# A macaron block on one core: new places for chains, rows, Gram products, scaling and loads, and the row sums on VectorE

## The chip, the core and the metric

The kernel runs on one core of a Trainium2 chip. The core has TensorE (PE in the profile, its weight loads PEld), VectorE (DVE), ScalarE (ACT), GpSimd (POOL) and SyncE (SP), which here only issues DMAs. Each engine runs its own instructions in the order written and waits at semaphores; there is no scheduler. The metric is the device time of one execution in microseconds (us), the median of several runs.

## What is computed

```python
x = x + 0.5 * ffn(layernorm(x), w_fc, w_proj)   # bitlinear, gelu, bitlinear
x = x + attn(layernorm(x), W, b)
x = x + 0.5 * ffn(layernorm(x), w_fc, w_proj)

def bitlinear(x, w):      # layer norm, then weights of -1, 0, 1 times one scale
    xn = layer_norm(x)
    return einsum('bsd,od->bso', absmax_quant(xn), ternarize(w))

def attn(x, W, b):        # norms and sum run over the sequence
    q, k, v = split(x @ W + b, 3)
    qn, kn = q / norm(q, axis=1), k / norm(k, axis=1)
    return qn * sum(kn * v, axis=1)
```

x is 2 x 2048 rows of 512 floats, w_fc is 2048 x 512, w_proj 512 x 2048, W 512 x 1536.

## The kernel before, in words

**Tiles and steps.** The 4096 rows are eight tiles of 512 rows, each four units of 128. Each tile passes the feed-forward block twice, so there are 16 tiles of work, n = 0 to 15; tiles 0 to 7 are the first pass, 8 to 15 the second. A tile is 16 steps, s = 0 to 15. Every engine's program is a loop over n and s. TensorE multiplies in step s by the first weights (`fc`) and, six steps late (LAG), by the second (`proj`); ScalarE (gelu and high half) and VectorE (low half) treat a quarter of the hidden values three steps late (DELAY), and SP turns it by a DMA transpose (`turn_g`) for `proj`.

**The first product** is done from tile 1 on with seven block products in place of eight (Strassen-Winograd). Four steps form a group G. VectorE must seed a bank between them: `seed_c12` (L1076) stands in steps 3, 7, 11 and 15, and the next group's first product on TensorE (L567) waits for it; `make_c22` (L1082) stands in steps 0, 4, 8 and 12.

**The rows.** The layer norm of a tile's rows is made in two pairs of units, K = 2n for the first pair of tile n + 1 and K = 2n - 1 for the second pair of tile n. Of each: VectorE takes statistics (`stats_F`, L1005), GpSimd makes scale and bias from them (`rows_F`, 14 tiny instructions, L407 to L421), VectorE scales (`row_F`, L1062), GpSimd makes four sums and differences of row halves (`sum_rows`, L468, L470, L471, L473, 128x256 each), ScalarE makes high halves (`high_F`, L833), VectorE low halves in three pieces (`low_F`, L1068), and SP turns them (`turn_x`, L305). TensorE needs pair 2n - 1 at step 8 of tile n and pair 2n at step 0 of tile n + 1.

**Finished units.** `post` on GpSimd (15 tiny instructions, L442 to L454) makes the scale cP and the bias nmc of a pair from sums of gelu. VectorE adds the bias row (`post_rows`, L1096), then the product from TensorE's bank A (`post_product`, L1105). `proj` may write a bank again when x_sub tells that it was read.

**Attention.** In tiles 1 to 8 the rows of tile n - 1 are scaled again (`rows_A` on GpSimd, `row_A` on VectorE, L1052), split in halves (L824, L1040), and TensorE adds them to a Gram matrix in four products (`gram`, L635), which VectorE stores (`gram_add`). When a batch is full, `quad` (steps of tiles 5 and 6, and of 9 and 10) takes norms and sums from it; GpSimd halves its diagonal blocks for that (L490, `GD`) and loads rows of W (`load_row`). In tiles 7 to 14 `q_product` (L654) multiplies a tile by the scaled query weights U, and `q_add_rows` (L1135 to L1139) adds the result. U is made in tiles 2 and 3 (`column_max`, `scaled`, `turn_U`).

**What sets the order** is these lists of steps:

```python
Q_AT = (2, 5, 8, 11)
G_AT = (13, 14, 15)
U_AT = ((2, 15), (3, 3), (3, 7), (3, 11))
```

**Tile 0** has VectorE also make the ternary weights (`ternary_f`, `ternary_p`, L1372 and L1374) and the weight blocks (`make_blocks`, L1285 to L1292). X holds raw weights in rows that are not loaded yet; `load_x` (GpSimd's queue, 512 KB each) brings two units, `load_WT` 512 KB of W.

## Time and profile before

| | before |
|---|---|
| median of 3 runs | 1105.36 us (1104.8 to 1106.36) |
| the profiled execution | 1105.39 us |
| its span from first to last instruction | 1103.6 us |
| PE busy | 1034.4 us (94%) |
| DVE busy | 748.2 us (68%) |
| ACT busy | 743.5 us (67%) |
| POOL busy | 470.4 us (43%) |
| mean granted clock of TensorE | 0.988 |

The span is the time between the first and the last instruction of the profile, and 1.8 us lie around it. Busy is the time in which an engine runs instructions that compute. A wait is given with what ended it. The granted clock is a share of full speed.

### The profile page before, as it was taken

How to read it: one execution, taken by the hardware profiler on the slowest of the kernel's cores; microseconds unless marked ns; L12 is line 12 of the kernel's file. 1: busy time of each engine (PE TensorE's matmuls, PEld its weight loads, DVE VectorE, ACT ScalarE, POOL GpSimd, SP SyncE). 2: the span in 40 equal slices, each digit the busy share in tenths (PEclk: the TensorE clock that was granted, in tenths of full speed). 3: DMA queues.
4: the chain of work that ended last, by engine and by line, in shares of the span. 5: the costliest groups of instructions: out<-in, count | busy, mean ns of one | idle time of the engine just before them, and what ended most of it. 6: DMA issues, size and time to landing. Idle time of an engine off the chain costs nothing.

```text
span 1103.6 us, 16706 instructions
## 1 busy us (share of the span) xinstructions
PE 1034.4 (94%) x5204; PEld 483.6 (44%) x5204; DVE 748.2 (68%) x1240; ACT 743.5 (67%) x1634; POOL 470.4 (43%) x1174
## 2 busy tenths in 40 slices
PE   2986899898999799999999999999999999999998
PEld 1432344443444344444454444455444444444443
DVE  7985758767675576778767774775776766655643
ACT  6753758576776555669667585565777768675774
POOL 0246746345364643533634354333434343444411
PEclk9998999999999899999999999999999999999999
DMA  9663675598765575565655747567677676675764
GB/s 342 134 101 76 128 158 110 103 167 133 143 110 98 100 149 107 114 114 102 105 101 91 147 92 144 124 135 134 120 129 142 122 138 116 129 144 108 130 123 105
DMA packets 437000, 139.79 MB, mean 127 GB/s; under 512 B 425904, under 2 KB 425904, under 8 KB 436400
## 3 DMA queue, kind: packets, MB, share of 16 engines
q1 hardware_dynamic: 430848, 123.00, 59.4%
q0 software_dynamic: 4512, 15.73, 5.0%
q8 instruction: 41, 0.67, 0.2%
q14 instruction: 47, 0.39, 0.1%
q10 hardware_dynamic: 1552, 0.01, 0.1%
HBM read 25.17 MB, written 8.39 MB: 30 GB/s over the span
## 4 chain that ended last, share of the span: by engine, by line
PE 61%; DVE 13%; POOL 9%; issue 7%; ACT 5%; DMA 4%; SPq 1%; ACTq 0%; DVEq 0%; POOLq 0%
PE A L618 24%; PE H L567 13%; PE S L654 7%; PE HY L567 6%; PE S L635 3%; PE HG L567 3%; DVE scratch L1088 2%; PE SQ L729 2%; DMA X<-x 2%; PE SQ L635 1%; DMA scratch<-scratch 1%; ACT scratch L872 1%; DVE st L1005 1%; DVE X L1096 1%; DVE scratch L1068 1%
## 5 line engine op out<-in xcount | busy, mean ns | idle before, releaser
L618 PE MATMUL A<-wp,scratch 128*128 128x512 fp8e4 x1984 | 468.2, 379 | 8.9 <-DMA scratch<-scratch 8.1
L618 PEld LDWEIGHTS A<-wp,scratch 128*128 128x128 f16 x1984 | 193.4, 98 | 245.2 <-DMA scratch<-scratch 12.2
L1088 DVE SCALAR_TENSOR_TENSOR scratch<-scratch,kap 128x512 f16<-128x512 f32 x256 | 198.6, 778 | 118.1 <-ACT scratch L865 117.1
L567 PE MATMUL H<-wf,xT 128*128 128x512 fp8e4 x960 | 230.9, 383 | 21.8 <-DVE HG L1076 19.6
L865 ACT ACTIVATE scratch<-scratch,kap 128x512 f16<-128x512 f32 x256 | 184.8, 722 | 8.3
L872 ACT ACTIVATE scratch<-scratch 128x512 fp8e4<-128x512 f32 x256 | 157.4, 615 | 0.0
L567 PEld LDWEIGHTS H<-wf,xT 128*128 128x128 f16 x960 | 92.4, 98 | 136.5 <-DVE HG L1076 26.0
L857 ACT ACTIVATE scratch<-scratch,hscale 128x512 f32<-128x512 f32 x60 | 43.2, 720 | 129.3 <-DVE scratch L1082 129.3
L567 PE MATMUL HY<-wf,xT 128*128 128x512 fp8e4 x480 | 123.7, 380 | 0.0
L407 POOL TENSOR_TENSOR pF<-st 128x2 f32<-128x2 f32 x30 | 16.0, 532 | 209.8 <-DVE st L1005 209.8
L857 ACT ACTIVATE scratch<-H,hscale 128x512 f32<-128x512 f32 x76 | 51.7, 680 | 66.7 <-PE H L567 60.7
L857 ACT ACTIVATE scratch<-HY,hscale 128x512 f32<-128x512 f32 x60 | 41.0, 684 | 73.8 <-PE HY L567 73.8
L654 PE MATMUL S<-U,qT 128*128 128x512 f16 x384 | 88.1, 379 | 0.0
L1082 DVE TENSOR_TENSOR scratch<-H,E 128x512 f32<-128x512 f32 x60 | 41.3, 689 | 47.0 <-PE H L567 46.9
L833 ACT ACTIVATE scratch<-scratch 128x512 f16<-128x512 f32 (+1 forms) x90 | 61.7, 686 | 16.4 <-DVE scratch L1062 13.1
L1068 DVE TENSOR_TENSOR scratch<-scratch 128x512 f16<-128x512 f32 (+1 forms) x90 | 70.7, 785 | 3.0 <-ACT scratch L833 3.0
L567 PEld LDWEIGHTS HY<-wf,xT 128*128 128x128 f16 x480 | 47.2, 98 | 56.3 <-issue 1.7
L442 POOL TENSOR_TENSOR g_half<-g_tot 128x8 f32<-128x8 f32 x32 | 8.1, 253 | 147.6 <-ACT scratch L872 147.5
L468 POOL TENSOR_TENSOR scratch<-scratch 128x256 f32<-128x256 f32 x30 | 24.0, 802 | 94.7 <-DVE scratch L1062 94.6
L1096 DVE SCALAR_TENSOR_TENSOR X<-Tsum,nmc,X 128x512 f32<-128x512 f32 x64 | 45.2, 747 | 28.1 <-POOL nmc L454 27.9
L857 ACT ACTIVATE scratch<-HG,hscale 128x512 f32<-128x512 f32 x60 | 41.0, 683 | 32.6 <-PE HG L567 32.6
L567 PE MATMUL HG<-wf,xT 128*128 128x512 fp8e4 x240 | 61.6, 379 | 0.0
(246 smaller groups left out, 1470.5 us busy)
## 6 DMA issues: line engine op xcount, KB each, us to landing
out<-X SPq DMA_DIRECT2D x32, 256.0 KB, 2.6
X<-x POOLq DMA_DIRECT2D x14, 512.0 KB, 5.1
X<-wfT SPq DMA_DIRECT2D x4, 1024.0 KB, 10.3
scratch<-scratch SPq DMA_TRANSPOSE x256, 3.3
qT<-WT POOLq DMA_DIRECT2D x12, 256.0 KB, 3.6
Gacc<-WT POOLq DMA_DIRECT2D x12, 256.0 KB, 3.4
X<-wpT SPq DMA_DIRECT2D x2, 1024.0 KB, 16.2
scratch<-wpT SPq DMA_DIRECT2D x2, 1024.0 KB, 16.3
```

What stands on the lines that cost most here:

```text
L567: last = nc.tensor.matmul(dst[:], xT_block(G // 2, rows, h, c), wf[:, G % 2, block, c, :], start=start and c == 0 and h == 0, stop=False, ...
L618: last = nc.tensor.matmul(A_of(u)[:], GT[:, Q % T_RING, 4 * h + f, :], wp[:, 4 * j + f, :], start=(first and f == 0 and h == 0), stop=(las ...
L635: last = nc.tensor.matmul(g[:, 0:w], hlA[:, l, s, m * P:(m + 1) * P], hlA[:, r, s, m * P:m * P + w], start=(s == 0 and i == 0), stop=(s == ...
L654: last = nc.tensor.matmul(S0[:], qT[:, DC * l + c, s * P:(s + 1) * P], U[:, 0, r, c, :], start=(c == 0 and i == 0), stop=(c == DC - 1 and ...
L833: nc.scalar.activation(hl_part(i, 0), fv[:, at:at + w], ACT.Copy).then_inc(ln_hi["F"], 1)
L857: nc.scalar.activation(gf[:, Q % G_RING, :], src, ACT.Gelu, scale=hscale[:, 0:1], accum_out=g_sum[:, n % 2, i, j:j + 1]).then_inc(gelu_don ...
L865: nc.scalar.activation(GP[:, Q % P_RING, 0:D], gf[:, Q % G_RING, :], ACT.Copy, scale=kap[:, 0:1]).then_inc(hi_done, 1)
L872: nc.scalar.activation(dump, gf[:, Q % G_RING, :], ACT.Square, saturate=False, accum_out=g_sq[:, n % 2, i, j:j + 1]).then_inc(sq_done, 1)
L1068: V.tensor_tensor(hl_part(i, 1), fv[:, at:at + w], hl_part(i, 0), ALU.subtract).then_inc(ln_lo["F"], 1)
L1082: V.tensor_tensor(gf[:, Q % G_RING, :], H[G % 2][:], E5[:], ALU.add).then_inc(c22_made, 1)
L1088: V.scalar_tensor_tensor(g[:, D:2 * D], gf[:, Q % G_RING, :], kap[:, 0:1], g[:, 0:D], ALU.mult, ALU.subtract).then_inc(lo_done, 1)
L1096: V.scalar_tensor_tensor(X[:, row, :], Tsum[:], nmc[:, i:i + 1], X[:, row, :], ALU.mult, ALU.add).then_inc(x_pre, 1)
```

## The change

The numbers of steps change, and with them what stands where:

- VectorE makes the four sums of a pair (`sum_rows`), one step behind `row_F`: steps 1 and 9. GpSimd no longer does.
- A pair's statistics come earlier: steps 2 and 10 (4 and 12 in tiles 7 to 14; 4 and 10 in tile 0), where they stood in steps 6 and 13. The pieces of pair 2n - 1 are made and turned in steps 2, 4, 5 and not in 2, 3, 4.
- The product is added before the bias row. The bank is free with the first of the two (a_read), and the rows are done with the second.
- `rows_A` is split into two pairs; the first stands at the head of GpSimd's tile. `row_A` goes from steps 8 and 10 to 4 and 9 in tiles 2 to 6 (9 and 11 in tile 1, 8 and 10 in tiles 7 and 8). The Gram products go from steps 13, 14, 15, 15 to 12, 13, 14, 15 in tiles 2 to 6.
- `q_product` goes to steps 0, 2, 7, 10 and its additions to 1, 3, 8, 11.
- Both loads of x for tile n + 2 stand at the head of GpSimd's tile n, and all four loads of W behind them in tile 1. `GD` goes from the head of GpSimd's tile to its end.
- `column_max` is in four parts, and U is scaled in tile 3 alone.

```diff
-        Q_AT = (2, 5, 8, 11)
-        G_AT = (13, 14, 15)
-        U_AT = ((2, 15), (3, 3), (3, 7), (3, 11))
+        Q_AT = (0, 2, 7, 10)
+        Q_ADD = (1, 3, 8, 11)
+        Q_ROW, Q_LOW = (1, 2, 5, 6), (2, 3, 6, 7)
+        U_HIGH, U_LOW, U_TURN = (2, 7, 11, 13), (3, 9, 13, 14), (4, 10, 14, 15)
...
+                if n == 1:
+                    self.row, self.high, self.low = (9, 11), (10, 12), (11, 13)
+                    self.gram, self.add = (14, 14, 15, 15), (15, 15, 16, 16)
+                elif n < NT - 1:
+                    self.row, self.high, self.low = (4, 9), (6, 10), (7, 11)
+                    self.gram, self.add = (12, 13, 14, 15), (13, 14, 15, 16)
+                else:
+                    self.row, self.high, self.low = (8, 10), (9, 11), (10, 12)
+                    self.gram, self.add = (13, 14, 15, 15), (14, 15, 16, 16)
...
             def tile(n, gram, nxt):
-                sum_rows(2 * n - 1)
+                o, r = quad_of(n, 0)
+                if n < NT - 2:
+                    if n == NT - 4:
+                        pool.wait_ge(u_lo, 8)
+                    load_x(2 * (n + 2))
+                    load_x(2 * (n + 2) + 1)
+                if n == 1:
+                    for c in range(4):
+                        load_WT(c)
                 if n == 1:
                     post(0)
-                o, r = quad_of(n, 0)
+                elif gram:
+                    rows_A(n - 1, 0, 2)
...
                 post(2 * n - 1)
                 if r == 0:
                     pool.wait_ge(g_lo, DC * (o + 1))
-                    for h in range(2):
-                        for c in range(DC):
-                            last = nc.gpsimd.tensor_scalar(GD[o][:, h, c, :], GH[o][:, h, c, c * P:(c + 1) * P],
-                                                           0.5, None, ALU.mult)
-                    last.then_inc(gd_ready, 1)
...
             load_x(4)
+            load_x(5)
             rows_F(1)
-            sum_rows(0)
+            rows_F(2)
...
+            def sum_rows(K):
+
+                dve.wait_ge(ln_v["F"], SUB + 2 * K + 2)
+                dve.wait_ge(ln_lo["F"], SUB + 3 * K)
+                V.tensor_tensor(row_half(S1), row_half(S3), row_half(A22), ALU.add).then_inc(x_summed, 1)
+                dve.wait_ge(x_summed, 4 * K + 1)
+                V.tensor_tensor(row_half(S3), row_half(A11), row_half(S3), ALU.subtract).then_inc(x_summed, 1)
+                V.tensor_tensor(row_half(S2), row_half(S1), row_half(A11), ALU.subtract).then_inc(x_summed, 1)
+                dve.wait_ge(x_summed, 4 * K + 3)
+                V.tensor_tensor(row_half(S4), row_half(A12), row_half(S2), ALU.subtract).then_inc(x_summed, 1)
...
+            def finished(n, s):
+
+                if n == 1:
+                    for i in {4: (0,), 5: (1, 2), 6: (3,)}.get(s, ()):
+                        post_product(0, i)
+                    for i in {5: (0,), 6: (1, 2, 3)}.get(s, ()):
+                        post_row(0, i)
+                elif s in (5, 6):
+                    post_product(n - 1, s - 3)
+                    post_row(n - 1, s - 3)
+                if s in (13, 14):
+                    post_product(n, s - 13)
+                if s == 15:
+                    post_row(n, 0)
+                    post_row(n, 1)
...
-                    if n == 1 and s == 0:
-                        make_blocks(1, 1)
-                    if n == 1 and s == 2:
-                        post_rows(0, 0)
...
-                    if s in (2, 3, 4):
-                        low_F(2 * n - 1, s - 2)
+                    if s == 1:
+                        sum_rows(2 * n - 1)
+                    if n == 1 and s == 1:
+                        make_blocks(1, 1)
+                    if s in (2, 4, 5):
+                        low_F(2 * n - 1, (2, 4, 5).index(s))
```

**VectorE at the head of tile 1.** L1449 / L1480 is the copy of the column sums that ends tile 0, L1291 and L1292 / L1315 and L1316 are weight blocks, L1062 is `row_F`, L1096 the bias rows, L1076 / L1087 the seed. Before:

```order
L1449 COPY Tsum<-HG 128x512
L1291 TENSOR_TENSOR wf<-wf 128x1024
L1292 TENSOR_TENSOR wf<-wf 128x1024
L1062 TENSOR_SCALAR scratch<-X,rf,nbF 128x512 x2
L1096 SCALAR_TENSOR_TENSOR X<-Tsum,nmc,X 128x512 x2
L1068 TENSOR_TENSOR scratch<-scratch 128x512
L1076 TENSOR_TENSOR HG<-H,E 128x512
```

After:

```order
L1480 COPY Tsum<-HG 128x512
L1062 TENSOR_SCALAR scratch<-X,rf,nbF 128x512 x2
L1069 TENSOR_TENSOR scratch<-scratch 128x256
L1071 TENSOR_TENSOR scratch<-scratch 128x256
L1072 TENSOR_TENSOR scratch<-scratch 128x256
L1074 TENSOR_TENSOR scratch<-scratch 128x256
L1315 TENSOR_TENSOR wf<-wf 128x1024
L1316 TENSOR_TENSOR wf<-wf 128x1024
L1079 TENSOR_TENSOR scratch<-scratch 128x512
L1005 BN_STATS st<-X 128x6 x2
L1087 TENSOR_TENSOR HG<-H,E 128x512
```

No bias row, which waits for GpSimd's nmc, stands ahead of the seed any more; four sums and two statistics do.

**GpSimd in tile 5**, from the end of `post` (nmc) to the next `rows_F` (pF). muT is the halved diagonal, qT<-WT rows of W, X<-x a load of x. Before:

```order
L454 TENSOR_TENSOR nmc<-pP,cP 128x2
L490 TENSOR_SCALAR muT<-scratch 128x128 x8
L531 DMA qT<-WT 128x512 x2
L386 DMA X<-x 128x2x512
L407 TENSOR_TENSOR pF<-st 128x2
```

After:

```order
L473 TENSOR_TENSOR nmc<-pP,cP 128x2
L534 DMA qT<-WT 128x512 x2
L425 TENSOR_TENSOR pF<-st 128x2
```

The eight halvings went to the tile's end and the load of x to its head.

**VectorE in tile 3, steps 7 to 10.** L1052 is `row_A`, L1040 its low half, L1476 / L1509 the low half of U. Before:

```order
L1076 TENSOR_TENSOR HG<-H,E 128x512
L1476 SCALAR_TENSOR_TENSOR scratch<-X,raS,scratch 128x512 x2
L1088 SCALAR_TENSOR_TENSOR scratch<-scratch,kap 128x512
L1082 TENSOR_TENSOR scratch<-H,E 128x512
L1062 TENSOR_SCALAR scratch<-X,rf,nbF 128x512 x2
L1052 TENSOR_SCALAR scratch<-X,rA,nbA 128x512 x2
L1088 SCALAR_TENSOR_TENSOR scratch<-scratch,kap 128x512 x2
L1068 TENSOR_TENSOR scratch<-scratch 128x512
L1040 TENSOR_TENSOR scratch<-scratch 128x512 x2
L1052 TENSOR_SCALAR scratch<-X,rA,nbA 128x512 x2
```

After:

```order
L1087 TENSOR_TENSOR HG<-H,E 128x512
L1040 TENSOR_TENSOR scratch<-scratch 128x512 x2
L1099 SCALAR_TENSOR_TENSOR scratch<-scratch,kap 128x512
L1093 TENSOR_TENSOR scratch<-H,E 128x512
L1062 TENSOR_SCALAR scratch<-X,rf,nbF 128x512 x2
L1099 SCALAR_TENSOR_TENSOR scratch<-scratch,kap 128x512
L1509 SCALAR_TENSOR_TENSOR scratch<-X,raS,scratch 128x512 x2
L1069 TENSOR_TENSOR scratch<-scratch 128x256
L1071 TENSOR_TENSOR scratch<-scratch 128x256
L1072 TENSOR_TENSOR scratch<-scratch 128x256
L1074 TENSOR_TENSOR scratch<-scratch 128x256
L1052 TENSOR_SCALAR scratch<-X,rA,nbA 128x512 x2
```

The first pair of `row_A` left step 8 for step 4, and the four sums stand in step 9 ahead of the second.

## Rows read from the trace of the kernel before

**Rows 1.** Windows: length, busy us (instructions) of PE, PEld, DVE, ACT, POOL, clock, DMA.

```profile
0.00:79.00 79.00, 56.27 (x260) 25.13 (x260) 66.35 (x83) 53.99 (x107) 18.72 (x35) 0.96 0.71 195
79.00:151.00 72.00, 58.19 (x275) 26.62 (x276) 47.87 (x71) 37.83 (x83) 45.63 (x111) 0.93 0.60 125
151.00:340.00 189.00, 177.69 (x891) 82.44 (x889) 132.71 (x214) 135.17 (x302) 90.98 (x234) 1.00 0.70 125
340.00:419.00 79.00, 72.30 (x431) 35.23 (x429) 48.95 (x97) 46.12 (x106) 39.54 (x92) 0.96 0.58 114
419.00:493.00 74.00, 70.55 (x410) 36.44 (x409) 53.82 (x118) 47.77 (x104) 32.98 (x84) 1.00 0.55 112
493.00:1034.00 541.00, 535.00 (x2652) 248.83 (x2650) 367.20 (x615) 376.51 (x827) 226.20 (x567) 1.00 0.66 123
```

**Rows 2.** PE's waits: releaser, us in total, times, longest.

```profile
PE H L567 <- DVE HG L1076: 19.6, 7, 10.7
PE A L618 <- DMA scratch<-scratch: 8.1, 7, 2.9
```

**Rows 3.** Timeline of PE in tile 1: start, us, instruction [idle before, releaser].

```profile
100.34 3.60 PE L567 MATMUL H<-wf,xT 128*128 128x512 fp8e4 x8 [10.71 <-DVE HG L1076]
```

**Rows 4.** Timeline of DVE from tile 0 to tile 1's first seed.

```profile
65.10 1.21 DVE L1068 TENSOR_TENSOR scratch<-scratch 128x512 f16<-128x512 f32 x1
...
88.54 1.00 DVE L1062 TENSOR_SCALAR scratch<-X,rf,nbF 128x512 f32<-128x512 f32 x2 [2.62 <-POOL nbF L421]
97.66 1.42 DVE L1096 SCALAR_TENSOR_TENSOR X<-Tsum,nmc,X 128x512 f32<-128x512 f32 x2 [8.12 <-POOL nmc L454]
...
99.59 0.69 DVE L1076 TENSOR_TENSOR HG<-H,E 128x512 f32<-128x512 f32 x1
```

**Rows 5.** Timeline of POOL there: the first instruction of `rows_F`.

```profile
79.30 1.76 POOL L407 TENSOR_TENSOR pF<-st 128x2 f32<-128x2 f32 x1 [8.53 <-DVE st L1005]
```

**Rows 6.** Groups by line and shape: count, busy us, mean ns, idle before.

```profile
L471 POOL TENSOR_TENSOR scratch<-scratch 128x256 f32<-128x256 f32 x30 | 27.7, 925 | 0.0
L1145 DVE TENSOR_TENSOR scratch<-Gacc,scratch 128x256 f16<-128x256 f32 x2 | 0.9, 426 | 2.7 <-ACT scratch L880 2.7
```

**Rows 7.** Timeline of POOL, DVE and PE in tile 5.

```profile
357.62 5.42 POOL L490 TENSOR_SCALAR muT<-scratch 128x128 f16<-128x128 f16 x8
...
370.19 1.29 DVE L1005 BATCH_NORM_STATS2 st<-X 128x6 f32<-128x512 f32 x2 [5.83 <-DMA X<-x]
...
373.39 3.59 PE L567 MATMUL H<-wf,xT 128*128 128x512 fp8e4 x8 [5.96 <-DVE HG L1076]
```

**Rows 8.** Timeline of DVE and PE in tile 3.

```profile
233.86 0.94 DVE L1068 TENSOR_TENSOR scratch<-scratch 128x768 f16<-128x768 f32 x1
...
250.14 1.69 DVE L1052 TENSOR_SCALAR scratch<-X,rA,nbA 128x512 f32<-128x512 f32 x2 [3.08 <-POOL nbA L421]
...
241.97 1.90 PE L567 MATMUL H<-wf,xT 128*128 128x512 fp8e4 x8
...
256.29 1.90 PE L618 MATMUL A<-wp,scratch 128*128 128x512 fp8e4 x8 [2.92 <-DMA scratch<-scratch]
258.17 1.90 PE L567 MATMUL H<-wf,xT 128*128 128x512 fp8e4 x8
...
266.80 2.75 PE L635 MATMUL S<-scratch 128*128 128x512 f16 x12 [1.55 <-issue]
```

**Rows 9.** DMA issues, whole span, then 262 to 272 us: count, us to landing.

```profile
scratch<-scratch SPq DMA_TRANSPOSE x256, 3.3
xT<-scratch SPq DMA_TRANSPOSE x90, 3.7
...
scratch<-scratch SPq DMA_TRANSPOSE x2, 7.3
```

**Rows 10.** Timeline of DVE and PE from tile 13 to 14.

```profile
962.27 0.95 DVE L1068 TENSOR_TENSOR scratch<-scratch 128x768 f16<-128x768 f32 x1
...
972.06 1.02 PE L567 MATMUL H<-wf,xT 128*128 128x512 fp8e4 x4 [0.81 <-DMA xT<-scratch]
```

More of the change, by code:

```diff
@@ L347, in _ @@
                         store(SUB * (n - 1) + s - 5)
[L348 to L350 removed]
+                    if n > NT and s in (1, 2):
+                        store(SUB * (n - 1) + s - 1)
                     if n == 0:
@@ L527, in tile @@
                     load_row(o, 1, 2 * DC + 2, 6)
+                    for h in range(2):
+                        for c in range(DC):
+                            last = nc.gpsimd.tensor_scalar(GD[o][:, h, c, :], GH[o][:, h, c, c * P:(c + 1) * P],
+                                                           0.5, None, ALU.mult)
+                    last.then_inc(gd_ready, 1)
             def load_row(o, slot, block, terms):
@@ L1362, in tile @@
                         hidden(*divmod(STEPS * n + s - DELAY, STEPS))
-                    if with_gram and s == 15:
-                        gram_add(n, 2)
-                        gram_add(n, 3)
+                    if with_gram and s == STEPS - 1:
+                        for m_ in range(DC):
+                            if Attention(n).add[m_] == STEPS:
+                                gram_add(n, m_)
             def ternary(j, src, dst, low, done):
@@ L1480, in _ @@
             dve.wait_ge(tsum_saved, 1)
-            tile(1, True, False, True)
-            for n in (2, 3):
-                tile(n, True, False, True, lambda b, n=n: scaled(n, b))
             def quad_rows(o):
@@ L1489, in quad_rows @@
                 dve.wait_ge(s_saved, 2 * (o + 1))
-            for n in range(4, 2 * NT):
-                tile(n, n <= NT, NT - 1 <= n < 2 * NT - 1, n < 2 * NT - 1, next_q=n < 2 * NT - 2)
+            for n in range(1, 2 * NT):
+                tile(n, n <= NT, NT - 1 <= n < 2 * NT - 1, n < 2 * NT - 1,
+                     {2: column_scale, U_TILE: scaled}.get(n), n < 2 * NT - 2)
                 if n == NT - 2:
```

196 lines of the change are left out of this document (86 added, 110 removed).

## The prediction

> **What bounds the kernel now.** I first read the windows [rows 1]. From 493 to 1034 us TensorE is busy for 535.0 of 541 us, so in half of the kernel only 6.0 us could be won, whatever the other engines do. Before that the shares differ: from 79 to 151 us it is busy 58.2 of 72, so 13.8 us idle; from 151 to 340 us 11.3 idle; from 340 to 419 us 6.7; from 419 to 493 us 3.5. The stretch up to 79 us has 22.7 idle, most of it the first loads and the ternary weights, which the change does not touch, and some 5 us lie behind the last product. So 41.3 us of TensorE's idle time between 79 and 1034 us are in reach (13.8 + 11.3 + 6.7 + 3.5 + 6.0). A little more is lost at the lower clock: the granted clock is 0.93 and 0.96 in the two windows with the long idle stretches. VectorE is busy 68% and never more than 73% in a window: 53.8 of 74 us from 419 to 493 us. So it is late by its order, not for want of time.
>
> Then I read who ends TensorE's waits [rows 2]: VectorE's seed of a bank ends 19.6 us in 7 waits, one of them 10.7 us long, and the transposes of hidden values 8.1 us in 7 waits. The timelines around the longest ones say why VectorE or a transpose is late, and there the change is to be priced.
>
> **Part 1: the head of tile 1.** TensorE sits idle 10.71 us and starts at 100.34 us, when the seed is made [rows 3]. The seed (99.59 us) stands behind the bias rows, which waited 8.12 us for GpSimd's nmc, and these behind `row_F` (88.54 us), which waited 2.62 us for GpSimd's scale and bias [rows 4]. GpSimd began that chain at 79.30 us, since the statistics in step 13 came only then [rows 5]. Both waits go: the statistics stand three steps earlier, so that the chain of some 9 us (79.30 to 88.5) is over before `row_F` is reached, and no bias row stands ahead of the seed.
>
> What is late next is VectorE's own work. It was free for `row_F` at 88.54 - 2.62 = 85.9 us. To that come the four sums of tile 0's pair, and the two weight blocks behind it (2.4 us by the fp8 block instructions of 1.22 us each) go to after `row_F`. A sum is 128x256; VectorE's nearest instruction of that size with two inputs takes 426 ns, against 925 ns for the slowest of the four on GpSimd [rows 6]. Four of them, with two waits for an own result of 0.1 us, less some overlap, are 1.7 us. GpSimd also issues one load more (0.8 us) ahead of the chain that VectorE waits for in tile 0. So `row_F` starts at 85.9 + 1.7 - 2.4 + 0.8 = 86.0 us. Behind it: 1.0 for `row_F`, 1.7 sums, 2.4 blocks, 0.6 low half, 1.3 statistics, 0.7 seed; the seed is made at 93.7 us instead of 100.3, a gain of 6.6 us.
>
> TensorE's idle stretch shrinks to 2 to 4 us, since its first product of this tile also starts some 2 us later (its last transposed piece stands behind the sums and the earlier statistics of tile 0). I expect that the clock then stays up. Before, the granted clock was 0.93 in this window [rows 1], and the eight matmuls behind the idle stretch took 3.60 us [rows 3] where the same eight take 1.90 at full clock [rows 8]: 1.7 us, and about 2.0 with what follows. Two more idle stretches of the tile, together 3.0 us, belong to the late `rows_A` and go in most part: 2.4. From this I take 1.0 off, for the six loads that now stand together at about 77 to 82 us, beside the transposes that start tile 1. Part 1: 6.6 + 2.0 + 2.4 - 1.0 = 10 us. The bounds are 4 us (clock still falls, transposes late) and 14 us (the whole 13.8 us).
>
> By the Trainium skill, page "DMA: Bandwidth & Descriptors", section "Issuing engines are not separate DMA queues", loads issued by GpSimd run on the same 16 DMA engines as SP's transposes, so a group of loads holds these up. The trace bears it out: two transposes of hidden values beside one 512 KB load took 7.3 us to land where the median is 3.3 us [rows 9]. Moving six loads together is where that rule speaks against the change; with 4 us on the first product, twice over, part 1 would be 3 us and the result 1084 us.
>
> **Part 2: tiles 2 to 4 (151 to 340 us, 11.3 us idle).** In tile 3 VectorE reaches `row_A` in step 8 and waits 3.08 us for GpSimd, since the statistics of the tile's last units come in step 6; the low half of a quarter is 3 us late with it, its transpose lands late, and TensorE waits 2.92 us [rows 8]. The same stands in tiles 2 and 4 with 1.3 and 0.8 us. After the change the first pair's statistics are in step 1 and its rows in step 4, the second's in steps 6 and 9: GpSimd has three steps of at least 3.3 us for a chain of some 4 us. I take 5 us of some 5.5. The Gram products wait in addition, 1.55 us in tile 3 [rows 8], some 5.5 us in three tiles, for low halves and for a bank to be read. They are spread over four steps and no bias row waits ahead of them: 3 us. Part 2: 8 us, bounds 3 and 11.
>
> **Part 3: tile 5 (340 to 419 us).** GpSimd halves eight blocks for 5.42 us before it issues a load of x, VectorE waits 5.83 us for that load with its statistics, the seed is behind them, and TensorE waits 5.96 us [rows 7]. Now the load stands two tiles ahead and the halvings at the tile's end, where their reader is four steps away: 5.4 us against 4 x 4.6 (a tile of 74 us in 16 steps). All 6.0 us go, and with them the lower clock: again 3.59 us for eight matmuls that should take 1.90, so 2.0 us. Part 3: 8 us, bounds 6 and 8.6.
>
> **Part 4: the rest.** From 419 to 493 us 1.9 of the 3.5 us wait for the quad's own terms, which don't move: 1 us. From 493 to 1034 us: 3 of 6.0 us, mostly late seeds and one or two late transposes, as at 972.06 us, where TensorE waited 0.81 us [rows 10]: the last piece (962.27 us) stood behind an addition of q and two bias rows in step 12, and has neither ahead of it now. Together 4 us, bounds 0 and 7.
>
> **Part 5: what is new.** VectorE gets 30 x 1.7 = 51 us of sums, and is then some 72% busy; it lies beside TensorE's work as long as a step on VectorE stays below TensorE's. I counted the fullest steps of the new order (a bank added, three bias rows, two statistics, a low half): 4.6 us in tile 1 and 3.5 us elsewhere, against 3.3 to 4.6 us. GpSimd loses some 100 us, which it does not need. The second new thing is the last piece of pair 2n - 1, made in step 5, not 4. In tile 3 it was made at 234.8 us [rows 8], landed 3.7 us later [rows 9] at about 238.6 (issue a little behind), and TensorE needed it at 242.8 us, halfway through the eight matmuls of 241.97 us. That is 4.3 us to spare, and a step is (258.17 - 241.97 - 2.92) / 4 = 3.3 us [rows 8]. So 1.0 us is left. I charge 2 us for both, bounds 0 and 16.
>
> One rule of the Trainium skill bears on the sums: page "SBUF — State Buffer", section "SBUF: two separate sides", says that a VectorE instruction with two SBUF inputs and a GpSimd one that reads SBUF exclude each other for their whole length. The trace agrees where the two meet: a low half takes 1.21 us at 65.10 us, beside GpSimd's last sum [rows 4], and 0.68 alone. By that rule VectorE gets back up to 0.5 us per pair, and GpSimd's tiny chains are held up instead; the result would be 1 us lower.
>
> **The sum.** 10 + 8 + 8 + 4 - 2 = 28 us from the profiled execution of 1105.39 us: 1077 us. That execution stands at the median of the three runs, 1105.36, so nothing is to be carried over.
>
> **The rivals.**
> - All goes: the 41.3 us of idle time except some 4, and 4 us of clock, with no new wait: about 1063 us. For it speaks that TensorE's late tiles already run without idle time; against it that every wait removed shows the one behind it.
> - The last pieces of pairs 2n - 1 come late. Only 1.0 us is left, and the pieces share the DMA engines with two loads at each tile's head. If 14 pairs are late by 1.1 us more than charged, 15 us: 1092 us.
> - Slower: VectorE is the bound by its order. If the sums in steps 1 and 9 stand ahead of work that TensorE waits for, each pair costs TensorE part of its 1.7 us plus what queues behind. It decides from 28 / 30 = 0.9 us per pair on; at 1.1 us per pair above the gains, 33 us: 1077 + 33 = 1110 us. Against it: the seeds come two steps behind each group of sums, and in tiles 11 to 15 VectorE waits for TensorE more than it makes it wait.
> - Nothing much happens: the seed is held at 100 us by another wait, in that case GpSimd's `post`, which still runs behind six load issues, and the small gains are spent on the new waits: 1105 us.
>
> **How the numbers follow.** The forecast, 1077 us, gets 0.66 and covers 1067 to 1087. All goes 0.09, late pieces 0.13, slower 0.07, nothing 0.05. The range that leaves out 2 in 10 reaches from 1064 to 1092 us. A measurement tells this kernel from no change from about 0.2% on, 2.2 us. Faster by more than that: 0.66 + 0.09 + 0.13 = 0.88; within 0.05; slower 0.07.
>
> **What would show it.** Right: the idle stretch at 100 us is below 4 us and the windows' clock is 1.00 from 79 to 420 us; VectorE has no wait for nbA in front of `row_A`, nor for a load of x behind tile 0; the seed of tile 1 stands at 92 to 95 us; the window that was 151 to 340 us is shorter by 6 to 10 us; the window behind it that was 541 us is 536 to 540. Wrong: waits of TensorE for xT or for transposes of hidden values that sum to over 12 us; a new wait of a seed for own sums; VectorE busy over 85% in a tile; a low clock in tile 1.

## The result, and the profile after

| | before | after |
|---|---|---|
| median of 4 runs each | 1105.08 us | 1069.74 us (1068.32 to 1071.49) |
| the profiled execution | 1105.39 us | 1068.32 us |
| its span | 1103.6 us | 1066.5 us |

The ratio is 0.9679, with a 95% interval from 0.9662 to 0.9696: 35.3 us less between the medians. The forecast was 1077 us, so 28 of these 35 us; the range held the time. Between the two profiled executions, in which the parts are counted below, it is 37.1 us.

The page of the profile after begins so (busy us, share of the span, instructions):

```profile
PE 1029.5 (97%) x5204; PEld 485.7 (46%) x5204; DVE 777.8 (73%) x1362; ACT 742.9 (70%) x1634; POOL 434.4 (41%) x1124
```

TensorE is busy 4.9 us less than before and idle 32.2 us less. The windows, which answer to [rows 1] (length, busy us of PE, PEld, DVE, ACT, POOL, clock, DMA share, GB/s), cut at the same places of the program as far as whole microseconds allow:

```profile
80.00:140.00 60.00, 56.17 (x275) 26.18 (x276) 47.48 (x77) 37.27 (x83) 38.96 (x95) 1.00 0.85 165
140.00:316.00 176.00, 175.91 (x893) 83.50 (x891) 136.90 (x240) 135.16 (x302) 91.88 (x240) 1.00 0.70 134
316.00:389.00 73.00, 70.24 (x429) 34.79 (x427) 50.04 (x105) 46.12 (x106) 36.71 (x92) 1.00 0.56 109
389.00:462.00 73.00, 69.91 (x409) 36.58 (x408) 54.46 (x126) 46.55 (x103) 31.69 (x85) 1.00 0.55 105
462.00:996.00 534.00, 532.96 (x2649) 249.37 (x2647) 387.83 (x679) 377.12 (x826) 198.59 (x525) 1.00 0.67 124
```

Tile 1 still has 3.8 us of idle time, tiles 2 to 4 none, tiles 5 and 6 about 3 us each, and the long stretch behind them 1.0 us where it had 6.0. The clock is 1.00 in every window. TensorE's waits, which answer to [rows 2] (releaser, us, times, longest):

```profile
PE H L570 <- DVE HG L1087: 3.3, 3, 1.9
PE SQ L621 <- DMA scratch<-scratch: 3.2, 1, 3.2
PE SQ L740 <- DVE scratch L1216: 2.6, 1, 2.6
```

The seeds' 19.6 us became 3.3, and of seven late transposes of hidden values one is left. The head of tile 1, on VectorE and on TensorE, answers to [rows 3, 4] (start, us, instruction, idle before and its releaser):

```profile
83.45 1.26 DVE L1062 TENSOR_SCALAR scratch<-X,rf,nbF 128x512 f32<-128x512 f32 x2
84.75 0.43 DVE L1069 TENSOR_TENSOR scratch<-scratch 128x256 f32<-128x256 f32 x1
...
86.35 1.22 DVE L1315 TENSOR_TENSOR wf<-wf 128x1024 fp8e4<-128x1024 fp8e4 x1
...
90.42 0.68 DVE L1087 TENSOR_TENSOR HG<-H,E 128x512 f32<-128x512 f32 x1
```

```profile
91.16 1.90 PE L570 MATMUL H<-wf,xT 128*128 128x512 fp8e4 x8 [0.52 <-DVE HG L1087]
...
99.67 1.67 PE L621 MATMUL SQ<-wp,scratch 128*128 128x512 fp8e4 x7 [3.16 <-DMA scratch<-scratch]
```

`row_F` has no wait any more, the seed is made at 91.1 us (forecast 93.7), and the eight matmuls behind it take 1.90 us and not 3.60. What is new is the 3.16 us for a transpose.

**The signs that the prediction named.** VectorE has no wait for nbA, and none for a load of x behind tile 0; the idle stretches near 100 us are below 4 us; the clock is 1.00 from 80 to 462 us in this execution. Three signs missed, all to the better side: the seed is made before 92 us, the stretch of tiles 2 to 4 is 13.1 us shorter and not 6 to 10, and tiles 7 to 14 take 534.3 us and not 536 to 540. Two of the signs of being wrong did appear in part: a seed of tile 5 is late behind VectorE's own sums (below), and in a repetition of the same kernel the clock falls in tile 1.

For the experiments one table is used throughout. It gives the time from one product of TensorE (the last of the old group, at a tile's start) to the same product of the next tile, in us, from the profiled execution of each kernel. The repetition of the changed kernel tells how far such numbers agree: 1.6 us in tile 1, 1.5 in tiles 7 to 14, under 1 us elsewhere. Ratios are to the kernel before, run beside each.

| kernel | median | tile 1 | 2 to 4 | 5 | 6 | 7 to 14 |
|---|---|---|---|---|---|---|
| before | 1105.1 | 72.2 | 189.1 | 78.6 | 73.9 | 540.5 |
| changed | 1069.7 | 60.2 | 176.0 | 72.6 | 73.0 | 534.3 |
| changed, repeated | 1070.9 | 61.8 | 176.0 | 73.3 | 73.1 | 535.8 |
| changed, sums on GpSimd | 1076.7 | 66.0 | 176.0 | 70.9 | 74.2 | 535.8 |
| changed, attention old | 1071.8 | 60.2 | 180.3 | 72.4 | 71.5 | 534.0 |
| changed, bias rows ahead | 1086.2 | 64.0 | 183.5 | 73.6 | 75.4 | 541.9 |
| changed, W loads later | 1067.0 | 57.8 | 176.0 | 73.3 | 74.6 | 535.7 |
| changed, last piece later | 1074.8 | 60.7 | 177.4 | 73.0 | 74.6 | 536.0 |
| changed, sums twice | 1082.2 | 61.0 | 179.8 | 74.0 | 75.9 | 536.8 |
| before, sums on VectorE | 1099.8 | 68.1 | 188.4 | 78.7 | 72.9 | 540.6 |
| before, loads and halvings | 1099.0 | 75.7 | 188.9 | 71.5 | 71.7 | 539.2 |
| and statistics | 1097.0 | 73.1 | 190.3 | 71.5 | 71.5 | 540.0 |
| and bias rows behind | 1088.8 | 67.4 | 184.8 | 72.3 | 71.5 | 540.5 |
| faster version | 1063.4 | 57.8 | 176.0 | 71.2 | 71.5 | 535.5 |

### The profile page after: what moved, and what is told of

It is laid out like the page before. It is cut to its first block, busy times and chain, and to the rows that moved or that the text cites. A ratio compares the mean times of both kernels' runs of the same rounds, so it can differ in the third digit from the quotient of the medians.

```text
span 1066.5 us, 16810 instructions
## 1 busy us (share of the span) xinstructions
PE 1029.5 (97%) x5204; PEld 485.7 (46%) x5204; DVE 777.8 (73%) x1362; ACT 742.9 (70%) x1634; POOL 434.4 (41%) x1124
## 4 chain that ended last, share of the span: by engine, by line
PE 81%; DVE 6%; POOL 3%; issue 3%; ACT 3%; DMA 3%; SPq 0%; ACTq 0%; POOLq 0%; DVEq 0%
PE A L621 34%; PE H L570 17%; PE HY L570 9%; PE S L657 8%; PE HG L570 4%; PE S L638 3%; PE SQ L732 2%; PE SQ L638 1%; DMA scratch<-scratch 1%; DVE scratch L1099 1%; DVE SB L1403 1%; PE H L562 1%; PE SQ L744 1%; DVE wp L1405 1%; ACT scratch L875 1%
## 5 line engine op out<-in xcount | busy, mean ns | idle before, releaser
L1099 DVE SCALAR_TENSOR_TENSOR scratch<-scratch,kap 128x512 f16<-128x512 f32 x256 | 190.8, 746 | 107.1 <-ACT scratch L868 105.9
L570 PE MATMUL H<-wf,xT 128*128 128x512 fp8e4 x960 | 227.1, 379 | 4.0 <-DVE HG L1087 3.3
L657 PEld LDWEIGHTS S<-U,qT 128*128 128x128 f16 x384 | 37.5, 98 | 45.8 <-issue 0.7
L1107 DVE SCALAR_TENSOR_TENSOR X<-A,cP,X 128x512 f32<-128x512 f32 x60 | 44.8, 747 | 17.8 <-POOL nmc L473 14.8
L425 POOL TENSOR_TENSOR pA<-stA 128x2 f32<-128x2 f32 (+1 forms) x15 | 7.4, 496 | 120.7 <-DVE stA L1005 120.5
```

The costliest lines, as they stand in the source:

```text
L570: last = nc.tensor.matmul(dst[:], xT_block(G // 2, rows, h, c), wf[:, G % 2, block, c, :], start=start and c == 0 and h == 0, stop=False, ...
L657: last = nc.tensor.matmul(S0[:], qT[:, DC * l + c, s * P:(s + 1) * P], U[:, 0, r, c, :], start=(c == 0 and i == 0), stop=(c == DC - 1 and ...
L1099: V.scalar_tensor_tensor(g[:, D:2 * D], gf[:, Q % G_RING, :], kap[:, 0:1], g[:, 0:D], ALU.mult, ALU.subtract).then_inc(lo_done, 1)
L1107: V.scalar_tensor_tensor(X[:, row, :], A_of(SUB * n + i)[:], cP[:, i:i + 1], X[:, row, :], ALU.mult, ALU.add).then_inc(a_read, 1)
```

## Experiment 1: who makes the sums

The theory of the prediction is that the places bring the gain and VectorE has room for the sums; the rival, that the sums' move is the cause. The first run undoes that move alone:

```diff
             def tile(n, gram, nxt):
+                sum_rows(2 * n - 1)
...
+                if nxt:
+                    sum_rows(2 * n)
                 post(2 * n)
...
```

> The changed kernel with one part undone: the four sums of a pair are GpSimd's again (first in its tile for pair 2n - 1, ahead of post(2n) for pair 2n), everything else stays in its new place. If the gain comes from the new places (my theory), VectorE gives the 1.7 us of a pair back and GpSimd's chains get longer by some 3.5 us a pair, most of it covered: 1072 to 1080 us against 1069.7, the loss in tiles 1 to 5. If the move of the sums is what brought the gain (rival), nearly all of the 35 us are lost: 1095 us or more. If VectorE is near its limit with the sums (second rival), this kernel is faster than the changed one: below 1067 us.

Measured: 1076.7 us, ratio to before 0.9735 (0.9721 to 0.9750). So 29 of the 35 us are there without the sums' move, and in tiles 2 to 4 nothing changed. What is lost most is lost in tile 1, 5.8 us, and not by slow sums. GpSimd's timeline shows the first sum beside VectorE's two weight blocks, and the loads of W only behind the sums; TensorE's shows who pays:

```profile
84.71 3.37 POOL L487 TENSOR_TENSOR scratch<-scratch 128x256 f32<-128x256 f32 x1 [2.24 <-DVE scratch L1077]
...
91.85 2.88 POOL L478 DMA_DIRECT2D X<-WT  x4
```

```profile
107.38 1.03 PE L636 MATMUL A<-wp,scratch 128*128 128x512 fp8e4 x2 [7.89 <-DMA scratch<-scratch]
```

The transpose it waits for was issued at 93.0 us, amid the loads' issues (91.9 to 94.7 us), and landed 14.3 us later. The sums decided when the loads go, and the loads were dear.

Tile 5 shows the other side: it takes 70.9 us here and 72.6 to 73.3 in the changed kernel. There four sums, 1.6 us, stand in step 1 ahead of two pairs of statistics and the seed, and TensorE waits for it; with the sums on GpSimd it does not. Among these runs it is the one place where the sums themselves cost something, 1.7 us or more:

```profile
331.29 1.90 PE L570 MATMUL H<-wf,xT 128*128 128x512 fp8e4 x8 [1.95 <-DVE HG L1087]
```

The other way round, the sums alone in the kernel before:

```diff
                     row_F(K)
+                if s == 9:
+                    sum_rows(K)
...
                         row_F(2 * n - 1)
+                    if s == 1:
+                        sum_rows(2 * n - 1)
```

> The kernel before with one part of the change alone: VectorE makes the sums (pair 2n - 1 in step 1, pair 2n in step 9), all other places are the old ones. My theory: the bias rows still wait for post, the statistics still come in steps 6 and 13, the halvings still stand ahead of the load; only GpSimd's chains start up to 3.5 us sooner. TensorE's wait for the seed of tile 1 stays above 8 us, that of tile 5 stays near 6: 1098 to 1106 us. Rival (the sums are the cause): 1070 to 1085 us. Second rival (VectorE is short of time): slower than before, 1110 us or more.

Measured: 1099.8 us, ratio 0.9943 (0.9929 to 0.9958). TensorE's wait for the seed of tile 1 is 7.22 us and not 10.71, since GpSimd's `post` starts sooner; VectorE's waits for nbA are untouched, 24.5 us in 8 against 24.6 in 8. The rival is out, and so is a VectorE short of time.

## Experiment 2: the loads of x and the halvings alone

```diff
             def tile(n, gram, nxt):
                 sum_rows(2 * n - 1)
+                if n < NT - 2:
+                    if n == 4:
+                        pool.wait_ge(u_lo, 8)
+                    load_x(2 * (n + 2))
+                    load_x(2 * (n + 2) + 1)
+                if n == 1:
+                    for c in range(4):
+                        load_WT(c)
...
```

with the eight halvings at the tile's end.

> The kernel before with the new places of GpSimd's loads and halvings alone. My theory: TensorE's 5.96 us in tile 5 go, and the slow clock behind them, together 6 to 8 us; in tile 1 the six loads together cost what they cost in the changed kernel, about 1 us in tile 0's end and one late transpose of 3 us, of which the long wait for the seed covers the most: 1097 to 1101 us. Rival (loads together are dear, or the halvings at the end hold another up): 1103 us or more.

Measured: 1099.0 us, ratio 0.9935 (0.9920 to 0.9950). Tile 5 gets 7.1 us shorter, near the 8 us forecast for part 3, and tile 6 gets 2.2 us shorter, where the prediction had 1 us from all edits together. Tile 1 gets longer by 3.5 us: six loads take GpSimd 4.4 us to issue, `post` stands behind them, and VectorE waits 12.54 us for nmc where it waited 8.12 [rows 4]:

```profile
101.71 1.42 DVE L1093 SCALAR_TENSOR_TENSOR X<-Tsum,nmc,X 128x512 f32<-128x512 f32 x2 [12.54 <-POOL nmc L454]
```

## Experiment 3: what made tiles 2 to 4 shorter

The prediction gave this to the new places of `row_A` and the Gram products. The run that puts them back:

```diff
                 elif n < NT - 1:
-                    self.row, self.high, self.low = (4, 9), (6, 10), (7, 11)
-                    self.gram, self.add = (12, 13, 14, 15), (13, 14, 15, 16)
+                    self.row, self.high, self.low = (8, 10), (9, 11), (10, 12)
+                    self.gram, self.add = (13, 14, 15, 15), (14, 15, 16, 16)
...
-                elif gram:
-                    rows_A(n - 1, 0, 2)
...
```

> The changed kernel with the attention rows, the Gram products and the additions of tiles 2 to 6 back in the old steps (rows in 8 and 10, products in 13, 14 and twice in 15, GpSimd's scale and bias for all four rows in one go), the sums on VectorE and all else as changed. My theory: tiles 2 to 4 lose most of the 13 us they had gained, tile 1 and tile 5 nothing: 1077 to 1083 us. Rival (GpSimd without sums is early enough in the old place too, and the new places of the rows bring nothing of their own): 1069 to 1073 us.

Measured: 1071.8 us, ratio 0.9692 (0.9676 to 0.9708). The theory fell: of the 13.1 us these tiles lose 4.3, and tile 6 gets 1.5 us shorter. I formed two others. Theory A: GpSimd's `rows_A` was late because it stood behind the next tile's `rows_F`, whose statistics came in step 6. Theory B: VectorE stood before bias rows whose nmc was not made, with everything else queued behind. For A the statistics were moved in the kernel of experiment 2:

```diff
-                if s == 6:
+                if s == (6 if with_q else 4 if n == 0 else 2):
                     stats_F(n, 0, with_q)
...
-                if s == 13:
+                if s == (13 if with_q else 10):
```

> The kernel before with the new places of loads and halvings (as in the run that had these alone, 1099.0 us) and, in addition, the statistics of the next tile's rows in steps 2 (tile 0: 4) and 10, not 6 and 13, outside the tiles with q; sums on GpSimd, attention rows, Gram products and bias rows in the old places. Theory A (GpSimd's scale and bias of the attention rows is late because it stands behind that of the next tile's rows, whose statistics came in step 6): VectorE's waits for nbA go, TensorE's waits of 0.8 to 2.9 us for transposes of hidden values in tiles 2 to 4 go, and the row_F of tile 1 comes 3 us sooner: tiles 2 to 4 5 to 7 us shorter, together 1088 to 1093 us. Theory B (the bias rows' wait for nmc ahead of the other work makes these waits): tiles 2 to 4 as before, 1096 to 1099 us.

Measured: 1097.0 us, ratio 0.9913 (0.9893 to 0.9933). Half of A is right: VectorE's waits for nbA fall from 21.6 to 6.1 us. But tiles 2 to 4 don't get shorter. The wait went elsewhere: in step 10 the statistics now stand with two low halves and two `row_A`, all ahead of the seed:

```profile
256.46 1.28 DVE L1002 BATCH_NORM_STATS2 st<-X 128x6 f32<-128x512 f32 x2
257.66 1.28 DVE L1037 TENSOR_TENSOR scratch<-scratch 128x512 f16<-128x512 f32 x2
258.86 0.99 DVE L1049 TENSOR_SCALAR scratch<-X,rA,nbA 128x512 f32<-128x512 f32 x2
259.77 0.74 DVE L1085 SCALAR_TENSOR_TENSOR scratch<-scratch,kap 128x512 f16<-128x512 f32 x1
260.43 0.69 DVE L1073 TENSOR_TENSOR HG<-H,E 128x512 f32<-128x512 f32 x1
```

```profile
261.18 2.31 PE L564 MATMUL H<-wf,xT 128*128 128x512 fp8e4 x5 [2.08 <-DVE HG L1073]
```

The same step 10 costs the changed kernel with the old attention rows 4.0 of its 4.3 us:

```profile
240.52 1.90 PE L568 MATMUL H<-wf,xT 128*128 128x512 fp8e4 x8 [1.33 <-DVE HG L1085]
```

1.33 us in each of tiles 2, 3 and 4, every time for a seed. So the new places of `row_A` make room for the early statistics in step 10. That they gain nothing by themselves was not run. For B, the order of the bias was added to the last kernel:

```diff
-                    if s in (4, 12):
-                        post_rows(*((n - 1, 1) if s == 4 else (n, 0)))
-                    if s in (5, 6):
-                        post_product(n - 1, s - 3)
-                    if s in (13, 14):
-                        post_product(n, s - 13)
+                    finished(n, s)
...
```

> The kernel before with the new places of loads, halvings and statistics (1097.0 us) and, in addition, the new order of the bias: the product of a row first, its bias row behind it in the same step or one later, and none ahead in steps 2, 4 and 12. Sums on GpSimd, attention rows, Gram products and pieces in the old places. Theory B (VectorE stands in steps 4 and 12 before bias rows whose nmc GpSimd has not made, and what stands behind them is late: seeds, low halves, Gram additions): tiles 2 to 4 fall from 190 to some 181 us, in tile 1 the 12.5 us of idle time fall to some 8, the rest then held by the transpose beside the loads: 1078 to 1086 us. Rival C (it is the new places of the pieces, the Gram products and the sums): tiles 2 to 4 stay at 187 us or more, 1088 to 1095 us.

Measured: 1088.8 us, ratio 0.9841 (0.9827 to 0.9854), at the lower end of C's range and above B's. Tile 1 gets 5.7 us shorter and tiles 2 to 4 get 5.5, to 184.8 us. B is true for part of it. What still stops TensorE in tiles 2 to 4 of this kernel are two rows:

```profile
PE H L565 <- DVE HG L1074: 6.1, 4, 2.5
PE SQ L633 <- DVE Gacc L1132: 1.8, 1, 1.8
```

Three of the four seeds, 5.1 us, stand in step 10 behind statistics, low halves and `row_A`, the place that the new steps of `row_A` clear. The addition to the Gram matrix (Gacc) stands behind VectorE's low half of U, which waited 3.96 us for ScalarE's high half. In the changed kernel both rows are gone in tiles 2 to 4, and that kernel, with the sums on GpSimd, takes 176.0 us there. And the bias order undone in the changed kernel:

```diff
-                    finished(n, s)
+                    if n == 1 and s == 2:
+                        post_rows(0, 0)
...
+                    if s in (4, 12):
+                        post_rows(*((n - 1, 1) if s == 4 else (n, 0)))
...
```

> The changed kernel with this one part undone: the bias rows stand ahead again, in steps 2 (tile 1), 4 and 12, the products in their steps behind. Theory B: tile 1 loses 3 us or more, since the seed stands behind post(0) again, and tiles 2 to 4 lose 5 to 10 us: 1077 to 1086 us. Rival C: 1070 to 1074 us.

Measured: 1086.2 us, ratio 0.9824 (0.9806 to 0.9842), 15.3 us over the changed kernel run beside it: B, just above its upper end, and the largest loss of any single part that was undone. Of the 7.5 us in tiles 2 to 4, 6.2 lie in tile 3. VectorE's waits for nmc, where the changed kernel has 17.9 us in 11 and 5.0 at the very end:

```profile
DVE X L1107 <- POOL nmc L473: 42.6, 21, 5.0
```

One of them, in tile 3, with what it delays:

```profile
221.44 1.42 DVE L1107 SCALAR_TENSOR_TENSOR X<-Tsum,nmc,X 128x512 f32<-128x512 f32 x2 [3.09 <-POOL nmc L473]
...
225.61 0.95 DVE L1079 TENSOR_TENSOR scratch<-scratch 128x768 f16<-128x768 f32 x1
```

```profile
234.93 1.02 PE L570 MATMUL H<-wf,xT 128*128 128x512 fp8e4 x4 [3.50 <-DMA xT<-scratch]
```

The last piece of the pair is made in step 5, and TensorE stands for its transpose; the granted clock is 0.66 in the 5 us behind this wait. In the changed kernel VectorE still waits for nmc in that tile, but a step later and shorter, with the middle piece already made and one bias row, not two, ahead of the last:

```profile
217.92 0.75 DVE L1107 SCALAR_TENSOR_TENSOR X<-A,cP,X 128x512 f32<-128x512 f32 x1 [1.71 <-POOL nmc L473]
...
219.38 0.95 DVE L1079 TENSOR_TENSOR scratch<-scratch 128x768 f16<-128x768 f32 x1
```

From the tile's first product the last piece is made after 20.3 us there and after 22.0 us with the bias rows ahead; the middle piece, ahead of the wait in one and behind it in the other, after 14.6 and 19.2 us. So the new order does not remove the waits, it takes work out from behind them.

## Experiment 4: the six loads together

```diff
                 if n == 1:
-                    for c in range(4):
-                        load_WT(c)
...
+                if n == 1:
+                    load_WT(0)
+                    load_WT(1)
                 post(2 * n)
+                if n == 1:
+                    load_WT(2)
+                    load_WT(3)
```

> The changed kernel with the four loads of W in tile 1 taken out of the row of six at its head: two go ahead of post(2), two behind it. In the changed kernel the six loads are under way from 82.2 to 99.3 us and the transpose of the last hidden values of tile 0 takes 14.5 us to land, for which TensorE waits 3.16 us. Theory (the loads hold up the transpose): it lands in some 4 us, the wait goes, TensorE's other waits stay: 1065 to 1068 us against 1069.7. Rival (the transpose would be late anyway, or the loads then hold up another one as long): 1069 to 1072 us.

Measured: 1067.0 us, ratio 0.9648 (0.9631 to 0.9665). The 3.16 us are gone, tile 1 is 2.4 to 4.0 us shorter, and the transpose that took 14.5 us to land takes 5.3; so the loads were the cause. In SyncE's queue the issue of the next transposes takes longer too. The changed kernel:

```profile
89.33 6.57 SPq L322 DMA_TRANSPOSE xT<-scratch  x1
95.99 3.08 SPq L339 DMA_TRANSPOSE scratch<-scratch  x1
```

and with the loads of W later:

```profile
89.00 1.23 SPq L322 DMA_TRANSPOSE xT<-scratch  x1
91.45 1.23 SPq L339 DMA_TRANSPOSE scratch<-scratch  x1
```

The repetition of the changed kernel shows the other price of the row of six. In both profiles GpSimd is busy for 4.4 us with the loads' issues ahead of `post`, and VectorE waits 3.1 us for nmc. In the first, TensorE is late by its 3.16 us for the transpose and then finds the next seed made. In the repetition the transpose cost nothing, and TensorE waited 3.28 us for that seed, at the lower clock afterwards (eight matmuls in 3.40 us, not 1.90; granted 0.70 from 105 to 110 us). With the loads of W later this seed costs 1.15 us.

> The changed kernel once more, beside the others of this call: 1069 to 1071 us by every theory.

Measured: 1070.9 us.

```profile
98.68 0.75 DVE L1107 SCALAR_TENSOR_TENSOR X<-S,cP,X 128x512 f32<-128x512 f32 x1 [3.07 <-POOL nmc L473]
```

```profile
106.78 3.40 PE L570 MATMUL H<-wf,xT 128*128 128x512 fp8e4 x8 [3.28 <-DVE HG L1087]
```

## Experiment 5: how much room is left

Two runs on the rivals that the prediction had priced. First, the last piece of pair 2n - 1 a step later:

```diff
-                    if s in (2, 4, 5):
-                        low_F(2 * n - 1, (2, 4, 5).index(s))
+                    if s in (2, 4, 6):
+                        low_F(2 * n - 1, (2, 4, 6).index(s))
...
```

and the same steps for its transpose on SyncE.

> The changed kernel with the low half and the transpose of the last piece of pair 2n - 1 one step later (step 6, not 5). In the changed kernel that piece lands 1.3 to 2.7 us before TensorE needs it in tiles 1 to 5 and 3 to 8 us in the others, where a step is 3.6 to 4.6 us. Theory (the spare time of this piece is what stands between the change and a new wait): TensorE waits for xT some 1 to 2 us in each of tiles 1 to 5 and hardly behind: 5 to 10 us slower, 1075 to 1080 us. Rival (the piece does not decide, since transposes behind the same queue or the order of products give it more time): 1069 to 1072 us.

Measured: 1074.8 us, ratio 0.9717 (0.9700 to 0.9733), 4 to 5 us slower, below the theory's range. TensorE's waits for xT are small and many:

```profile
PE H L570 <- DMA xT<-scratch: 2.5, 7, 0.6
```

I had reckoned with a step of TensorE; on VectorE the piece moved only from 161.8 to 164.4 us in tile 2, 0.4 us of it because everything stands that much later there, and its spare time was 1.7 us. So a few tenths were missing each time, 0.3 us by TensorE's wait in that tile. The 2 to 3 us beyond these waits lie in tiles 6 and 10, where they come and go without this edit too. Tile 10 takes 73.4 us in the one profile of the changed kernel and 74.9 in the other, by a late transpose. In tile 6 TensorE waits 2.5 to 2.6 us for a term of the quad in each of these kernels; it takes 73.0 and 73.1 us in the changed kernel, and 74.6 here and with the loads of W later, where the granted clock behind that wait is 0.66 and not 1.00.

Second, three of the four sums made twice:

```diff
                 V.tensor_tensor(row_half(S1), row_half(S3), row_half(A22), ALU.add).then_inc(again, 1)
+                dve.wait_ge(again, 3 * K + 1)
+                V.tensor_tensor(row_half(S1), row_half(S3), row_half(A22), ALU.add).then_inc(x_summed, 1)
...
```

> The changed kernel with three of the four sums of every pair made twice by VectorE (the same values written again, each behind a wait for the first), some 1.4 us more of VectorE's time per pair, 42 us in all. Theory (VectorE is busy 73% and what TensorE needs from it stands far enough behind the sums): the last pieces of pairs 2n - 1 use up their 1.3 to 2.7 us, little more: 1071 to 1078 us. Rival (VectorE's time decides by now): most of the 42 us show, 1095 us or more.

Measured: 1082.2 us, ratio 0.9780 (0.9759 to 0.9800), between the two. VectorE's busy time grew by 35.0 us (812.8 against 777.8), and the kernel by 11.4 to 12.5: a third of it shows. Most of it shows by seeds:

```profile
PE H L571 <- DVE HG L1094: 11.5, 8, 3.3
```

Tile 0 grows by 2.4 us, tiles 2, 3, 5 and 6 by 1.3 to 2.9 us each (tile 6 by the quad's term and not by a seed), tile 4 by 0.2 and tiles 11 to 14 by nothing.

## A version that beats both

It takes the loads of W later, the old attention steps in tiles 5 to 7, and the statistics of tile 5 in step 4:

```diff
-                elif n < NT - 1:
+                elif n < NT - 3:
                     self.row, self.high, self.low = (4, 9), (6, 10), (7, 11)
...
-                if s == (4 if with_q or n == 0 else 2):
+                if s == (4 if with_q or n in (0, NT - 3) else 2):
...
```

> A try at a faster version: the changed kernel with the loads of W later in tile 1 (that alone measured 1067.0 us), the attention rows and Gram products of tiles 5 to 7 in the old steps (in the run that had them there tile 6 took 71.5 us, not 73.0), and the statistics of the next tile's first rows in step 4, not 2, in tile 5, where the seed stands behind them and TensorE waits 1.96 us. Theory (each of these waits is local and its own): tile 6 gives 1.5 to 3 us, tile 5 one to 2.5: 1062 to 1065 us. Rival (one wait goes, another comes in its place, as the tile 10 of the run with later loads showed with 1.3 us more): 1065 to 1069 us.

Measured: 1063.4 us (1062.43 to 1064.47), ratio to before 0.9611 (0.9597 to 0.9624), against 0.9683 (0.9669 to 0.9696) for the changed kernel run beside it: 7.4 us faster than that. Tile 6 gives 1.6 us, since GpSimd issues the first loads of W's rows without standing before `rows_A`'s statistics (in the changed kernel VectorE waits 5.0 us for one, and TensorE 2.6 us for VectorE, L1216 above). Tile 5 gives 1.4 to 2.1 us. The waits for seeds are 2.5 us in 4, one of them 1.2 us in tile 1. What remains outside tile 0 beside them is tile 10's transpose, 1.4 us, and small change.

## Why the prediction was right, point by point

**The whole.** 28 us were forecast and 37.1 came between the two profiled executions. By terms: part 1 was -10 and is -11.0 (tile 1 shorter by 12.0, its start later by 1.0); part 2 was -8 and is -13.1; part 3 was -8 and is -6.0; part 4 was -4 and is -7.1 (0.9 in tile 6, 6.2 in tiles 7 to 14); part 5 was +2 and is contained in these differences, mostly in tile 5. That is 1.0 + 5.1 - 2.0 + 3.1 + 2.0 = 9.2 us more than forecast. The time lies in the range since that reaches 10 us to either side; the terms are less good than the total, as parts 2 and 4 are short by 8 us together.

**Part 1** holds in its mechanism. The sums take 1.6 us where 1.7 were worked out (84.75 to 86.35 us); the seed is made 2.6 us sooner than forecast, since `row_F` stands at 83.5 us and not at 86.0. That is 85.9 less the two blocks' 2.4: the 1.7 us of tile 0's sums and the 0.8 us of the load, which I had added, don't show there, and why is open. The clock's 2.0 us came in the profiled execution; in the repetition the clock falls in tile 1 all the same. For the six loads I charged 1.0 us; they cost 2.4 to 4.0 us of tile 1, by one of two roads in each execution: the late transpose, or GpSimd's `post` behind the loads' issues, which the prediction named under "nothing much happens". The Trainium skill's rule (page "DMA: Bandwidth & Descriptors", section "Issuing engines are not separate DMA queues") that loads from GpSimd's queue run on the engines of the transposes agrees with the trace: a transpose issued beside them took 14.5 us to land. Its price in the forecast's rival sentence, 4 us twice over for a result of 1084 us, was too high, as 2.7 to 3.9 us were all there was to get back.

**Part 2** had the size wrong and half of the cause. The time of tiles 2 to 4 fell by more than the 11.3 us of idle time in [rows 1], as TensorE's busy time in them fell too. I read the 3.08 us wait of `row_A` in [rows 8] as a wait that goes when `row_A` moves. Undoing that move costs 4.3 of 13.1 us, and by another road, the seed of step 10; undoing the bias order costs 7.5. The failed step is that I took the idle time of TensorE, gave each piece to the wait that the row names, and priced one of VectorE's waits in this stretch, that for nbA. Beside its wait for the high half of the hidden values, which the change leaves (21.4 us before, 24.5 after), the kernel before had three large ones from 151 to 340 us:

```profile
DVE scratch L1476 <- ACT scratch L977: 11.5, 4, 5.3
DVE scratch L1052 <- POOL nbA L421: 9.2, 3, 3.1
DVE X L1096 <- POOL nmc L454: 5.0, 4, 2.6
```

The wait for nmc came in only as half a sentence beside the Gram products. The largest, in which VectorE's low half of U waits for ScalarE's high half, came in nowhere, though the change moves it: in the changed kernel 0.4 us of it are left. In tile 2 an addition to the Gram matrix stands behind 5.28 us of it, and TensorE waits 1.78 us for that addition; the same 1.8 us stand in every kernel with the old places of U (experiments 1 to 3) and in none with the new. The waits for nmc, on the other hand, did not go:

```profile
DVE X L1107 <- POOL nmc L473: 6.8, 5, 2.0
```

**Part 3** was right in its mechanism: in experiment 2, alone, tile 5 fell by 7.1 us. In the changed kernel it fell by 6.0 and, repeated, by 5.3 us, at and below the lower bound of 6, since a seed stands behind the sums and the earlier statistics there (1.95 us of TensorE's waits for L1087).

**Part 4** was short by 3 us. With the bias rows ahead tiles 7 to 14 take 541.9 us, with all of the change 534.3 to 535.8, so the bias order is needed for it; I had priced it at one place, 0.81 us at 972 us. It is not enough: added to the old places it brings these tiles nothing (540.0 and 540.5 us). Which other edit it needs there was not run.

**Part 5.** VectorE got 50.5 us of sums, and its busy time rose by 29.6 us, and by 26.2 against the run that has the sums on GpSimd (751.6 us). Neighbouring instructions overlap a little, so these shares can't be subtracted from each other; with the durations of all its other instructions added up, they take 799.6 us and not 816.2, 16.6 us less, 0.55 us per pair, where the forecast had up to 0.5. The low half of the hidden values, 256 times, takes 746 ns and 771 with the sums on GpSimd. The rule of the Trainium skill (page "SBUF — State Buffer", section "SBUF: two separate sides") that a VectorE instruction with two SBUF inputs and a GpSimd one that reads SBUF exclude each other agrees with that, as with GpSimd's 3.37 us for one sum beside VectorE's blocks in experiment 1. But 5.1 of the 16.6 us are `row_A`'s, which has one such input: 0.54 us each and 0.70 with the sums on GpSimd. The price of the sums that I looked for in the last pieces came at another place, the seed of tile 5.

**The rivals.** Late pieces: the spare time was read rightly as 1 to 2 us, but one more step costs 0.3 us a pair, not 1.1, so 1092 us was overpriced. VectorE the bound: the break-even was 0.9 us per pair, and sums made twice cost 0.4 us per pair; it was far away. All goes, 1063 us: the changed kernel did not get there, but the faster version did, by its own three edits.

What stays open: between the bias order's kernel (184.8 us in tiles 2 to 4) and the changed one with sums on GpSimd (176.0) lie 8.8 us. TensorE's waits account for 7.9: 5.1 for the seeds of step 10, 1.8 for the addition behind U, 1.0 for one more seed. The new places of U, q and the pieces were not run one by one, so that moving U alone would bring its 1.8 us is read from the traces and not shown.

## What to carry to other kernels

Price a wait on an engine in order by what is queued behind it there, also when the row that stops TensorE names something else: sum that engine's own waits by releaser, within the stretch to be priced, before pricing the edits. Over the whole kernel the waits for nmc are 27.9 us, in tiles 2 to 4 only 5.0, and what an edit is worth is what stands behind them. The parts of such a rearrangement don't add up (2.0 us for early statistics alone, 8.2 for the bias order on top, 15.3 when that order alone is undone), since each one makes the room that another needs. Before bundling loads at a stage's head, look at which queue's issues stand behind them as well as at the transfers that run beside them.

## What the hardware showed

The issue of a DMA can itself take longer beside other transfers: SyncE took 6.57 us for one transpose's issue beside six loads of 512 KB (3.50 us in the repetition), and 1.23 us with four of the loads moved away. How this comes about no run shows.

The idle time that ends in a lower clock need not be long, and its length does not decide. In the repetition of the changed kernel 3.28 us of idle time stood ahead of eight matmuls that took 3.40 us, in the first profile 3.16 us stood ahead of a window with the clock at 1.00. In tile 6 TensorE was idle for 2.57 us in the first profile, and the clock stayed at 1.00; with the loads of W later it was idle for 2.60 us at the same place, and from 405 to 410 us the granted clock was 0.66, the lower of the two levels for most of it.
